# Attention scores with shift rows: one padded transpose and a blockwise placement in place of four transposes and one placement

## The diff under test

The shift of a group is held as 128 columns, of which 32 hold 2 x 4 rows for each of four query tiles and the rest are zero. One transpose of 128x128 puts them into the last 128 columns of the bank of unit 7, which uses 384 of 512 columns, ahead of the matmuls of that unit. ScalarE copies the 32 rows four times, once for each query tile, with a scale per row that is one for the rows of that tile and zero for the others; these four copies stand before the exponentials of unit 7, where the single copy stood after the evacuation of the previous group's output. The contraction has 128 rows instead of 104. The banks alternate without the exception that the shift had needed, and which bank a unit has depends on the group.

```diff
@@ -51,7 +51,7 @@
 BIG = 1.0e30
 
 ROWS = 3 * HG * D
-ROWS_SHIFTED = ROWS + 2 * HG
+ROWS_SHIFTED = ROWS + 2 * HG * NT
 
 
 MAX_UNITS = [(0, (0, 1)), (0, (2, 3)), (1, (0, 1)), (1, (2, 3)), (2, (0, 1, 2, 3)), (3, (0, 1, 2, 3))]
@@ -60,12 +60,12 @@
 EXP_UNITS = [(3, (0,)), (3, (1,)), (3, (2,)), (3, (3,)), (2, (0,)), (2, (1,)), (2, (2,)), (2, (3,)),
              (1, (0, 1)), (1, (2, 3)), (0, (0, 1, 2, 3))]
 NV = len(EXP_UNITS)
-SHIFT_PLACE = 8
-
-
-def exp_bank(v):
-
-    return v % 2 if v < SHIFT_PLACE else (v + 1) % 2
+SHIFT_UNIT = 7
+
+
+def exp_bank(g, v):
+
+    return (g + v) % 2
 
 
 
@@ -100,7 +100,8 @@
 
 IDENT, MASK, SEL, TRI, REV = 0, P, 2 * P, 2 * P + (NP - 1) * P, 2 * P + (NP - 1) * P + EG * EG
 ONES = REV + E
-NCONST = ONES + HG
+TILE = ONES + HG
+NCONST = TILE + NT
 
 
 def follower(b, g, stage):
@@ -133,7 +134,9 @@
     c[:, TRI:TRI + EG * EG] = (np.arange(EG)[None, :] < np.arange(EG)[:, None]).astype(np.float32).reshape(1, -1)
     c[:, REV:REV + E] = E - np.arange(E)
     for j in range(HG):
-        c[ROWS + j, ONES + j] = c[ROWS + HG + j, ONES + j] = 1.0
+        c[ROWS + j:ROWS_SHIFTED:HG, ONES + j] = 1.0
+    for t in range(NT):
+        c[2 * HG * t:2 * HG * (t + 1), TILE + t] = 1.0
     return c
 
 
@@ -182,7 +185,7 @@
         qk_split = sb("qk_split", [P, 2, 2, T], F32R)
         vraw = sb("vraw", [P, NT, C])
         negmax = sb("negmax", [P, 2, NT, HG])
-        shift = sb("shift", [P, NT, 2 * HG])
+        shift = sb("shift", [P, P])
         o_raw = sb("o_raw", [P, G, T])
         rsum = sb("rsum", [P, NT, H])
         oT_hi = sb("oT_hi", [P, T], F32R)
@@ -242,7 +245,7 @@
         weights_hi, weights_lo = sem("weights_hi"), sem("weights_lo")
         operands_cleared, ones_placed, half_set = sem("operands_cleared"), sem("ones_placed"), sem("half_set")
         scores_ready, maxes_done = sem("scores_ready"), sem("maxes_done")
-        shift_hi, shift_split = sem("shift_hi"), sem("shift_split")
+        shift_hi, shift_split, shift_cleared = sem("shift_hi"), sem("shift_split"), sem("shift_cleared")
         shift_in_psum, shift_placed = sem("shift_in_psum"), sem("shift_placed")
         st_ready, exps_done, masks_done = sem("st_ready"), sem("exps_done"), sem("masks_done")
         pv_done, o_evacuated = sem("pv_done"), sem("o_evacuated")
@@ -443,30 +446,24 @@
                                             start=False, stop=True)
                 last.then_inc(scores_ready, 1)
 
-            def shift_rows(b, g):
-
-                n = b * G + g
-                pe.wait_ge(shift_split, n + 1)
-                if not (isinstance(n, int) and n == 0):
-
-                    pe.wait_ge(exps_done, n * NV + (SHIFT_PLACE - 1 - NV))
-                for t in range(NT):
-                    last = nc.tensor.transpose(ps_b[0][0:2 * HG, P * t:P * t + P], shift[:, t, :], ident)
-                last.then_inc(shift_in_psum, 1)
-
-            def scores_T(b, g, v):
+            def shift_rows(b, g, bank):
+
+                pe.wait_ge(shift_split, b * G + (g + 1))
+                nc.tensor.transpose(ps_b[bank][:, T - P:T], shift[:, :], ident).then_inc(shift_in_psum, 1)
+
+            def scores_T(b, g, v, shift_of=None):
 
                 k, heads = EXP_UNITS[v]
                 n = b * G + g
                 if v == 0:
-                    pe.wait_ge(shift_placed, n + 1)
-                if v == SHIFT_PLACE + 1 and not (isinstance(n, int) and n == B * G - 1):
-                    pe.wait_ge(shift_placed, n + 2)
-                elif not (isinstance(n, int) and n == 0 and v < 2):
-
-                    pe.wait_ge(exps_done, n * NV + (v if v == SHIFT_PLACE else v - 1))
+                    pe.wait_ge(shift_placed, n * NT + NT)
+                if not (isinstance(n, int) and n == 0 and v < 2):
+
+                    pe.wait_ge(exps_done, n * NV + (v - 1))
+                if shift_of:
+                    shift_rows(*shift_of, exp_bank(g, v))
                 width = P * (k + 1)
-                bank = ps_b[exp_bank(v)]
+                bank = ps_b[exp_bank(g, v)]
                 for i, j in enumerate(heads):
                     last = nc.tensor.matmul(bank[:, i * width:i * width + width],
                                             km[0:ROWS_SHIFTED, g, j, P * k:P * k + P],
@@ -551,11 +548,9 @@
                         project_T(use("k"), 1)
                     scores_T(b, g, 6)
                     scores_ahead(4)
-                    scores_T(b, g, 7)
+                    scores_T(b, g, SHIFT_UNIT, follower(b, g, stage))
                     if has_before:
                         values(*before, 0)
-                    if follower(b, g, stage):
-                        shift_rows(*follower(b, g, stage))
                     if g == 3 and tail:
                         pe.wait_ge(xf_ready, b)
                         transpose_tiles(use("xfT"), xf)
@@ -589,7 +584,8 @@
                 scores(0, 0, u)
             for u in range(NU // 2):
                 scores(0, 1, u)
-            shift_rows(0, 0)
+            pe.wait_ge(shift_cleared, 1)
+            shift_rows(0, 0, 1)
             iteration(0, tail=False, stage=True)
             with pe.Fori(1, B - 1) as b:
                 iteration(b, tail=True, stage=True)
@@ -730,11 +726,14 @@
                 nc.scalar.activation(vraw[:, :, :].rearrange("p t c -> p (t c)"), bank_of(number), ACT.Identity
                                      ).then_inc(misc_evacuated, 1)
 
-            def place_shift(b, g):
+            def place_shift(b, g, bank):
 
                 act.wait_ge(shift_in_psum, b * G + (g + 1))
-                nc.scalar.activation(qd[ROWS:ROWS_SHIFTED, g, :], ps_b[0][0:2 * HG, :], ACT.Identity
-                                     ).then_inc(shift_placed, 1)
+                for t in range(NT):
+                    nc.scalar.activation(qd[ROWS:ROWS_SHIFTED, g, P * t:P * t + P],
+                                         ps_b[bank][0:ROWS_SHIFTED - ROWS, T - P:T], ACT.Identity,
+                                         scale=cst[0:ROWS_SHIFTED - ROWS, TILE + t:TILE + t + 1]
+                                         ).then_inc(shift_placed, 1)
 
             def exponentials(b, g, v):
                 k, heads = EXP_UNITS[v]
@@ -744,7 +743,7 @@
                     act.wait_ge(pv_done, n * NT - k)
                 act.wait_ge(st_ready, n * NV + (v + 1))
                 width = P * (k + 1)
-                src = ps_b[exp_bank(v)][:, 0:len(heads) * width].rearrange("p (h q) -> p h q", q=width)
+                src = ps_b[exp_bank(g, v)][:, 0:len(heads) * width].rearrange("p (h q) -> p h q", q=width)
                 nc.scalar.activation(pt[:, k, heads[0]:heads[0] + len(heads), T - width:T], src, ACT.Exp
                                      ).then_inc(exps_done, 1)
 
@@ -775,15 +774,16 @@
                 for g in range(G):
                     before = (b, g - 1) if g else (b - 1, G - 1)
                     for v in range(NV):
+                        if v == SHIFT_UNIT and follower(b, g, stage):
+                            act.wait_ge(st_ready, (b * G + g) * NV + (v + 1))
+                            place_shift(*follower(b, g, stage), exp_bank(g, v))
                         exponentials(b, g, v)
-                        if v == SHIFT_PLACE - 1 and g == 1 and not tail:
+                        if v == SHIFT_UNIT and g == 1 and not tail:
                             act.wait_ge(weights_lo, 3)
-                        if v == SHIFT_PLACE - 1 and (tail or g):
+                        if v == SHIFT_UNIT and (tail or g):
                             if tail and g == 1:
                                 act.wait_ge(misc_ready, use("otr3") + 1)
                             evacuate_o(*before)
-                        if v == SHIFT_PLACE - 1 and follower(b, g, stage):
-                            place_shift(*follower(b, g, stage))
                         if v == 2 and g == 0 and not stage:
                             gate_exponentials(0, ROUTED_EARLY)
                         if v == 0 and g == 0 and stage:
@@ -818,7 +818,7 @@
             read_qk(0, use_number(None, "k"), 1)
             act.wait_ge(misc_evacuated, use_number(None, "k") + 1)
             read_v(0, use_number(None, "v"))
-            place_shift(0, 0)
+            place_shift(0, 0, 1)
             iteration(0, tail=False, stage=True)
             with act.Fori(1, B - 1) as b:
                 iteration(b, tail=True, stage=True)
@@ -1289,10 +1289,11 @@
                     pool.wait_ge(shift_in_psum, n)
                 carry_wait()
                 src = negmax[:, g % 2, :, :]
-                nc.gpsimd.tensor_scalar(shift[:, :, 0:HG].bitcast(F32R), src, 1.0, 1.0, ALU.mult, ALU.mult
+                halves = shift[:, 0:2 * HG * NT].rearrange("p (t i) -> p t i", t=NT)
+                nc.gpsimd.tensor_scalar(halves[:, :, 0:HG].bitcast(F32R), src, 1.0, 1.0, ALU.mult, ALU.mult
                                         ).then_inc(shift_hi, 1)
                 pool.wait_ge(shift_hi, n + 1)
```

(3 more changed lines are left out.)

## What the kernel has to compute

```python
q = (x @ Wq.T + bq).reshape(B, T, H, D)      # B, T, C = 8, 512, 128; H = 16, D = 8
k = (x @ Wk.T + bk).reshape(B, T, H, D)
v = (x @ Wv.T + bv).reshape(B, T, H, D)
scores = einsum('bqhd,bkhd->bhqk', q, k) * attn_scale[0]
scores = where(mask, -inf, scores)           # causal in chunks of 64
out = einsum('bhqk,bkhd->bqhd', softmax(scores), v).reshape(B, T, C) @ Wo.T + bo
x = x + layernorm(out)                       # then x + layernorm(ffn(layernorm(x)))
```

## The kernel as it stood

| | |
|---|---|
| time, median of 3 runs | 652.78 us (652.7 to 653.39) |
| profiled execution | 650.73 us, span 648.7 us, granted clock 0.956 |
| TensorE busy | 593.9 us, 92% |
| VectorE busy | 474.7 us, 73% |
| ScalarE busy | 361.6 us, 56% |
| GpSimd busy | 305.8 us, 47% |
| busy between 100 and 200 us | TensorE 98.58, VectorE 77.57, ScalarE 64.06, GpSimd 45.47 us |

### Profiler output for the unedited kernel

How to read it: one execution, slowest core, us unless ns; L and a number is a source line. 1 busy time by engine, 2 the same in 40 slices (tenths; PEclk the granted TensorE clock), 3 DMA queues, 4 the chain that set the end, 5 groups by cost and what they waited for, 6 DMA issues and landing times.

```text
span 648.7 us, 12440 instructions
## 1 busy us (share of the span) xinstructions
PE 593.9 (92%) x3688; PEld 387.4 (60%) x3688; DVE 474.7 (73%) x949; ACT 361.6 (56%) x641; POOL 305.8 (47%) x449
## 2 busy tenths in 40 slices
PE   3588999999999999999999999888998879999993
PEld 2254556566566566556556656446877557787772
DVE  3785776976976876876867768884697977767764
ACT  3056666666665666666556666535556345555451
POOL 5724443544544544534633543542473435546653
PEclk9579999999999999989989999859999999999997
DMA  8311211221221220220220322000102011011001
GB/s 272 94 35 22 53 26 24 53 57 21 52 57 21 51 58 19 51 60 15 51 62 2 61 35 100 2 32 1 34 1 82 1 50 49 2 49 49 16 0 33
DMA packets 20717, 28.35 MB, mean 44 GB/s; under 512 B 4272, under 2 KB 9040, under 8 KB 20560
## 3 DMA queue, kind: packets, MB, share of 16 engines
q1 hardware_dynamic: 20688, 28.00, 17.7%
HBM read 9.11 MB, written 6.29 MB: 24 GB/s over the span
## 4 chain that ended last, share of the span: by engine, by line
PE 67%; DVE 14%; POOL 8%; issue 5%; ACT 4%; DMA 1%; SPq 0%; POOLq 0%; ACTq 0%; DVEq 0%
PE ps_b L471 12%; PE ps_o L487 11%; PE ps_a L438 10%; PE ps_a L441 4%; DVE negmax L936 4%; PE ps_a L398 4%; PE ps_a L400 4%; PE ps_a L399 4%; PE ps_m L497 2%; POOL km L1376 2%; DVE after L903 2%; PE ps_o L398 2%; POOL rstd L1253 2%; PE ps_o L399 2%; PE ps_o L400 2%
## 5 line engine op out<-in xcount | busy, mean ns | idle before, releaser
L748 ACT ACTIVATE pt<-ps_b 128x512 f32<-128x512 f32 (+1 forms) x352 | 191.5, 558 | 128.6 <-PE ps_b L471 124.7
L936 DVE TENSOR_REDUCE negmax<-ps_a 128x2 f32<-128x1024 f32 (+2 forms) x192 | 196.9, 1040 | 43.1 <-PE ps_a L441 41.1
L471 PE MATMUL ps_b<-qd,km 104*128 104x256 f32 (+3 forms) x512 | 168.7, 389 | 5.4 <-ACT pt L748 4.1
L1376 POOL TENSOR_TENSOR km<-pt,km 128x512 fp32r<-128x512 f32 x72 | 92.9, 1290 | 90.7 <-ACT km L839 89.7
L471 PEld LDWEIGHTS ps_b<-qd,km 104*128 104x128 f32 x512 | 85.2, 195 | 75.1 <-ACT pt L748 37.5
L1276 POOL TENSOR_SCALAR_AFFINE_SELECT pt<-pt 64x512 f32<-64x512 f32 x128 | 88.2, 689 | 76.8 <-ACT pt L748 56.6
L438 PE MATMUL ps_a<-km,qd 96*128 96x512 f32 (+1 forms) x352 | 114.8, 401 | 10.4 <-DMA km<-qk_split 7.2
L487 PE MATMUL ps_o<-pt,vaug 128*32 128x512 f32 (+3 forms) x1024 | 99.7, 465 | 2.3 <-POOL pt L1281 2.3
L832 ACT ACTIVATE pt<-ps_a,b13c 128x512 f32<-128x512 f32 x72 | 49.4, 688 | 63.2 <-PE ps_a L400 62.3
L1170 DVE SCALAR_TENSOR_TENSOR pt<-ps_a,b13c,pt 128x512 f32<-128x512 f32 x64 | 47.8, 747 | 35.8 <-PE ps_b L616 31.3
L438 PEld LDWEIGHTS ps_a<-km,qd 96*128 96x128 f32 x352 | 63.2, 199 | 15.4 <-issue 7.3
(11 more groups left out here) (151 smaller groups left out, 864.1 us busy)
## 6 DMA issues: line engine op xcount, KB each, us to landing
qd<-qk_split SPq DMA_DIRECT2D x32, 128.0 KB
km<-qk_split SPq DMA_DIRECT2D x128, 32.0 KB
qd<-qk_split SPq DMA_DIRECT2D x32, 64.0 KB
km<-qk_split SPq DMA_DIRECT2D x128, 16.0 KB
xfT_kept<-xfs_hi SPq DMA_DIRECT2D x8, 256.0 KB, 2.1
xfT_kept<-xfs_lo SPq DMA_DIRECT2D x8, 256.0 KB, 2.2
xfT_hi<-xfT_kept SPq DMA_DIRECT2D x8, 256.0 KB, 3.1
xfT_lo<-xfT_kept SPq DMA_DIRECT2D x8, 256.0 KB, 3.4
```

What stands on the lines that cost most here:

```text
L471: last = nc.tensor.matmul(bank[:, i * width:i * width + width], km[0:ROWS_SHIFTED, g, j, P * k:P * k + P], qd[0:ROWS_SHIFTED, g, 0:width], ...
L748: nc.scalar.activation(pt[:, k, heads[0]:heads[0] + len(heads), T - width:T], src, ACT.Exp).then_inc(exps_done, 1)
L936: nc.vector.tensor_reduce(negmax[:, g % 2, t, heads[0]:heads[0] + len(heads)], src, AX.X, ALU.max, negate=True).then_inc(maxes_done, 1)
L1376: nc.gpsimd.tensor_tensor(h_lo[p % 3], hbuf[p % 3], h_hi[p % 3].bitcast(F32), ALU.subtract).then_inc(h_split, 1)
```

## Expected

TensorE was taken as nearly always busy in attention, ScalarE just behind. Per batch, groups 0 to 3 counted 0, +0.35, -0.25 and +0.45 us, about +0.5 us, +4 us in all: 656 us, range 648 to 661.

## Measured

Slower: a run takes 3.9% more time than it did.

The changed kernel takes 679.18 us (median of 4 runs, 675.53 to 682.87) against 653.0 us for the kernel before, a ratio of 1.039 (95% interval 1.0338 to 1.0442): about 26 us slower. The profiled execution took 682.87 us with a span of 680.8 us, at the long end of its runs; TensorE's busy time went from 593.9 us (92%) to 606.5 us (89%), although it has 96 instructions fewer.

What follows compares the result with a forecast made beforehand.

Steps and rivals of the forecast that it cites:

- the four placements cost ScalarE 1.1 us in place of 0.58 us: Attention stage, ScalarE, each head group: four copies of 128 columns at an estimated 0.27 us each, 0.5 us more per group.
- groups 1 and 3 would lose 0.35 and 0.45 us: TensorE before unit 10, where it already waits 0.16 us (group 1, weight load) and 0.46 us (group 3): delay lands there.
- everything behind the placements ends only 0.4 to 0.5 us later: ScalarE after the placements: unit 7's exponential, the output evacuation and unit 8 end 0.4 to 0.5 us later.
- group 0 loses nothing, because the output transposes cover the delay: Group 0 of a batch: output transposes or the value projection cover ScalarE's delay, counted as 0 us.
- group 2 gains 0.25 us: Group 2 of a batch: output transposes or the value projection cover ScalarE's delay, counted as -0.25 us.
- dropping three transposes gives at best some 0.3 us per group, 9 to 10 us in all: TensorE, attention stage: three of four shift transposes removed, gaining at best this much where TensorE itself sets the pace.
- 128 rows of contraction cost no more than 104: TensorE's matmuls contracting over 128 rows instead of 104: no cost, since their time follows the columns.

## Looking back

### Why the prediction was wrong

The forecast was slower, by about 3 us (656 us, 648 to 661); the kernel got slower by 26 us. The main cause: ScalarE's work between unit 7 and unit 10 of each group got longer and its order worse, and TensorE, which it feeds, stands for it and works longer at its lower clock. In the attention stage of the profiled executions TensorE stands 32.3 us in place of 11.6 us (20.7 us more), the lower clock costs some 17 us more, and 4.5 us of work are saved. The forecast had the direction and the longer placements, but not the stall before the output transposes, which makes up half of the added standing, nor the clock. Experiments bear out both length and order: one copy in place of four (with the first tile's shift for all tiles) took the changed kernel from 679.2 to 665.75 us, moving the four copies back behind the evacuation took it to 672.65 us, both together to 659.18 us; and in the kernel before, delaying only the evacuation of the previous group's output behind the exponential of unit 8 took it from 652 to 663.6 us.

- **That the four placements cost ScalarE 1.1 us in place of 0.58 us: right, in part by luck.** They take 1.11 us together. But one of them takes 0.342 us and not the estimated 0.27 us, and one behind another they overlap by 0.086 us each, which the estimate did not have; the two errors cancel.
- **That groups 1 and 3 would lose 0.35 and 0.45 us: right for group 3, too small for group 1.** In group 1 the wait ahead of unit 10 went from nothing on TensorE itself to 0.48 us, in group 3 from 0.46 to 0.96 us; from shift transpose to shift transpose, in a batch at 2.4 GHz, the stretches that begin in these groups got 0.77 and 0.52 us longer.
- **That everything behind the placements ends only 0.4 to 0.5 us later: wrong for what matters here.** It holds for the exponential of unit 8, which began 0.47 us later, counted from the start of unit 7's matmul. The exponential of unit 7 and the evacuation had stood ahead of the single copy, so all 1.11 us of the placements came in front of them; they began 1.2 us later.
- **That group 0 loses nothing, because the output transposes cover the delay: the step that failed first.** Those transposes do not cover it, they wait for it: they read what ScalarE evacuates, the evacuation stands behind the exponential of unit 7, and that had just been put behind 1.11 us of placements. TensorE stood 1.56 us for them in a batch, 10.8 us over seven, and the stretch that begins in group 0 got 1.28 us longer, more than half of the 2.3 us by which a batch at 2.4 GHz grew. The forecast counted them as work that fills TensorE's time and did not ask what they read. With the evacuation alone delayed in the kernel before, TensorE stood 1.62 us for them in a batch, 11.3 us in all, and the time rose by 11.7 us.
- **That group 2 gains 0.25 us: right.** The stretch that begins in group 2 got 0.36 us shorter.
- **That dropping three transposes gives at best some 0.3 us per group, 9 to 10 us in all: mostly not to be had.** The two durations behind it, 0.53 us for four transposes and 0.11 us for one, would even give 0.42 us. TensorE's work in a batch fell by 0.5 us, 0.12 us a group. Only the stretch from group 2 got shorter; with one copy behind the evacuation, a batch still took 49.7 us against 49.3 us, although its work was 0.7 us less. An engine that is nearly always busy can still be held by another at a few points in each round, and work taken from it between those points can come out as waiting.
- **The clock: missing from the sum.** Over the attention stage the granted clock was 0.93 in place of 0.97, worth some 17 us in the profiled execution: a batch of the changed kernel took 51.6 us at 2.4 GHz throughout and 54.6 us with a stretch of about 6.8 us at 1.2 GHz. Between 200 and 420 us of the span each such stretch began 1.1 or 1.2 us after the end of a stall for ScalarE of 1.0 or 1.6 us; equal stalls between 100 and 200 us were not followed by one. The Trainium skill, page "TensorE: Matmul & The Clock Gate", section "A second HAM failure mode: psum-queue depth-cycling", tells of a kernel whose TensorE stops briefly so often that the clock goes back and forth between its two levels; this trace agrees in kind, with five stretches of 3.4 to 6.8 us at 1.2 GHz between 200 and 420 us of the span, where before there were two of about 3.4 us up to 416 us (behind that the kernel before has a longer one, 8 of its 11 us of clock in this stage). But the clock does not follow the stalls strictly: with the evacuation delayed in the kernel before, TensorE stood 1.6 us in every batch at a granted clock of 0.98, and with the placement cut into four it stood only 0.3 us more in a batch, yet most executions had 0.943 over the whole program. What decides it was not isolated, and how much of the 17 us the stalls alone bring stays open.
- **That 128 rows of contraction cost no more than 104: right.** The kernel before with 24 added rows of zeros took 650.99 us (ratio 0.9991, 0.996 to 1.0022).

Where the loss of 26 us lies, by undoing: about 13 us go with the length of the copies, 6.5 us with their place (each with what the clock gives back), and about 7 us remain with both undone. These 7 us are not settled; the transpose ahead of unit 7 (0.11 us in the chain of each group), a copy that is 0.1 us longer than the one before, and waits for VectorE that are 4.8 us longer in all than before (row maxima, and one at the end of the stage) point the right way and were not tried separately.

### What to carry to other kernels

Before work is put in front of something on a feeding engine, list what stands behind it there and who reads each of these results: a consumer on the busiest engine that looks like filling work may be the one that waits. Small pieces saved on an engine that waits for another at fixed points can come back as waiting, so the chain through the other engine has to be shortened first. And when the busiest engine is TensorE, a forecast of new stalls needs a term for its clock, with a range as wide as the runs scatter: here one and the same kernel (the kernel before, with its placement cut into four) took 651.64 us at a mean granted clock of 0.978 and 658 to 660 us at 0.943.

### What the runs showed of the hardware

A copy of 128 columns on ScalarE took 0.248 us with a constant scale (8 rows) and 0.342 us with a scale per row (32 rows), 0.094 us more; one copy of 512 columns took 0.584 us without it and 0.679 us with it, the same step. The copies differ in rows too, so that the per-row scale is what costs this is not shown by itself. Four in a row took 0.74 and 1.11 us, less than four times one. The Trainium skill, page "ScalarE: Activation LUTs", section "What ACT_TABLE_LOAD costs", states that each per-partition pointer operand adds about 93 ns and that ACTIVATEs back to back overlap by about as much; both agree with these runs (the step is 0.094 us, the overlap (4 x 0.342 - 1.11) / 3 = 0.086 us).
